# Attention with a linear context and a gated residual: the fold of the context on four corners of the array, context transposes in one visit, the gate inside the normed product, the residual on GpSimd

## The diff under test

- **Fold.** In all steps but the drain a product takes only its own batch's 64 rows of kctxT and foldT; batch 0 goes into bank small[0], batch 1 into small[1] (now two halves of one tile, small_pair), in an order that goes round the four combinations of batch and half of the columns. DVE reads both banks with one instruction.
- **Key transpose 0** stands ahead of the fold on PE. Its own wait is for the last key exponential, which counts on a semaphore of its own (k_done); its last two transposes wait for the context copy and the squared norms' copy. On ACT the last two key exponentials go ahead of the context copy (steps 2 to 15).
- **Context transposes.** Both batches in one visit after key transpose 2, alternating, one copy by DVE.
- **Gate.** DVE's normed product multiplies by the gate too; x plus yn is added on POOL at the start of the next step. DVE's second statistics move ahead of the reciprocals.
- **less_zero** of a step's weights moves one place up on DVE.

```diff
-        small = [st.enter_context(nc.psum_tensor(f"small{i}", [P, 512], F32)) for i in range(2)]
+        small_pair = st.enter_context(nc.psum_tensor("small_pair", [P, 2, 512], F32))
+        small = [small_pair[:, i, :] for i in range(2)]
...
+            def residual_added(k):
+                pool.wait_ge(yn_ready, k + 1)
+                pool.tensor_tensor(xall[:, k, :], xall[:, k, :], yn[:, :], ALU.add).then_inc(x1_done, 1)
...
+                if residual and at_least(p, 3):
+                    residual_added(p - 3)
...
+            residual_added(PAIRS - 3)
+            pool.wait_ge(ct_mm, PAIRS)
...
-                                   scale=-1.0, accum_out=ksum[:, k_slot(b, t):k_slot(b, t) + 1]).then_inc(k_exp, 1)
+                                   scale=-1.0, accum_out=ksum[:, k_slot(b, t):k_slot(b, t) + 1]).then_inc(k_done if (t, b) == (OT - 1, 1) else k_exp, 1)
...
                     squared_norms()
                     q_maxima()
+                    k_exps(3)
                     context()
                 else:
                     context()
                     q_maxima()
-                k_exps(3)
...
+                    if not drain:
+                        for t in range(OT):
+                            for b in range(2):
+                                for e in range(2):
+                                    last = pe.matmul(small[b][half(e), t * C:(t + 1) * C],
+                                                     kctxT[half(b), t * P + e * DH:t * P + (e + 1) * DH],
+                                                     foldT[half(b), b, 2 * t + e, :], start=True, stop=True)
+                        last.then_inc(m_mm, 1)
+                        return
...
-                    elif not combine:
-                        pe.wait_ge(k_exp, 8 * p + 8)
+                    else:
+                        pe.wait_ge(k_done, p + 1)
                     for slot in range(2 * OT):
                         b, ot = divmod(slot, OT)
+                        if combine and t == 0 and slot == 2 * OT - 1:
+                            pe.wait_ge(pool_consts, 2)
+                            pe.wait_ge(a_evac, r + 1)
+                            if residual:
+                                pe.wait_ge(ss_evac, r)
...
-                def ctx_transposed(b):
+                def ctx_transposed():
 
                     if not project:
                         return
                     pe.wait_ge(pool_consts, 2)
-                    if not combine:
+                    if combine:
+                        pe.wait_ge(m_evac, r + 1)
+                    else:
                         pe.wait_ge(fold_ready, 4)
-                    elif b:
-                        pe.wait_ge(m_evac, r + 1)
-                    elif residual:
-                        pe.wait_ge(ss_evac, r)
-                    else:
-                        pe.wait_ge(ct_evac, 2 * r + 2)
                     for t in range(NT):
-                        last = pe.transpose(small[1 - b][:, t * C:(t + 1) * C], ctx_raw[half(b), par, t * P:(t + 1) * P],
-                                            ident[half(b), half(b)])
+                        for b in range(2):
+                            last = pe.transpose(small[b][:, t * C:(t + 1) * C], ctx_raw[half(b), par, t * P:(t + 1) * P],
+                                                ident[half(b), half(b)])
                     last.then_inc(ct_mm, 1)
...
-                    pe.wait_ge(ct_evac, 2 * p + 1)
+                    pe.wait_ge(ct_evac, p + 1)
...
                 less_max(0)
+                k_transposed(0)
                 fold_context()
-                k_transposed(0)
                 spread_reciprocals(1)
                 q_logits(1)
                 less_max(1)
                 k_transposed(1)
                 spread_reciprocals(2)
-                ctx_transposed(1)
                 q_logits(2)
                 less_max(2)
                 k_transposed(2)
-                ctx_transposed(0)
+                ctx_transposed()
                 spread_reciprocals(3)
                 q_logits(3)
                 less_max(3)
...
-            def normed_output(r2):
-                dve.wait_ge(rn_mm, r2 + 1)
-                dve.wait_ge(y_evac, 2 * (r2 + 1))
-                bank = rn_bank(r2) if isinstance(r2, int) else small[0][:, :]
-                dve.tensor_tensor(yn[:, :], y0[:, :], bank, ALU.mult).then_inc(yn_ready, 1)
-
             def normed_and_gated(r2):
                 dve.wait_ge(rn_mm, r2 + 1)
                 dve.wait_ge(y_evac, 2 * (r2 + 1))
-                dve.wait_ge(x1_done, r2)
+                if at_least(r2, 1):
+                    dve.wait_ge(x1_done, r2)
                 dve.scalar_tensor_tensor(out=yn[:, :], in0=rn_bank(r2), scalar=gate_col[:, 0:1], in1=y0[:, :],
                                          op0=ALU.mult, op1=ALU.mult).then_inc(yn_ready, 1)
-
-            def gated(r2):
-                dve.wait_ge(yn_ready, r2 + 1)
-                dve.scalar_tensor_tensor(out=xall[:, r2, :], in0=yn[:, :], scalar=gate_col[:, 0:1],
-                                         in1=xall[:, r2, :], op0=ALU.mult, op1=ALU.add).then_inc(x1_done, 1)
...
+                    if drain:
+                        dve.tensor_tensor(fold[:, :, :], small[0][:, :].rearrange("o (s c) -> o s c", c=C),
+                                          kinv[:, 1 - par, :].unsqueeze(2).to_broadcast([P, 2 * OT, C]),
+                                          ALU.mult).then_inc(m_evac, 1)
+                        return
+                    dve.tensor_tensor(fold[:, :, :].rearrange("o (b t) c -> o b t c", b=2),
+                                      small_pair[:, :, 0:OT * C].rearrange("o b (t c) -> o b t c", c=C),
+                                      kinv[:, 1 - par, :].rearrange("o (b t) -> o b t", b=2).unsqueeze(3).to_broadcast(
+                                          [P, 2, OT, C]), ALU.mult).then_inc(m_evac, 1)
...
-                def context_rows(b):
-                    dve.wait_ge(ct_mm, 2 * p + 2 - b)
-                    dve.tensor_copy(ctxT[:, :, half(b)],
-                                    small[1 - b][:, 0:NT * C].rearrange("n (t c) -> n t c", t=NT)).then_inc(ct_evac, 1)
+                def context_rows():
+                    dve.wait_ge(ct_mm, p + 1)
+                    dve.tensor_copy(ctxT[:, :, :].rearrange("n t (b c) -> n b t c", b=2),
+                                    small_pair[:, :, 0:NT * C].rearrange("n b (t c) -> n b t c", c=C)).then_inc(ct_evac, 1)
...
+                    if at_least(p, 3):
+                        second_stats(p - 3)
                     reciprocals()
                     q_maxima(2)
                     k_maxima(2)
                     q_maxima(3)
-                    if at_least(p, 3):
-                        gated(p - 3)
                     k_maxima(3)
-                    if at_least(p, 3):
-                        second_stats(p - 3)
                 if drain:
-                    gated(p - 3)
+                    reciprocals()
                     second_stats(p - 3)
...
                     nibbles(p, *weights)
+                    less_zero(p, *weights, 0)
                 normalise(0)
                 bound_norms(r2)
                 folded()
                 normalise(1)
                 if weights:
-                    less_zero(p, *weights, 0)
-                context_rows(1)
+                    less_zero(p, *weights, 1)
                 normalise(2)
-                if weights:
-                    less_zero(p, *weights, 1)
-                context_rows(0)
+                context_rows()
                 normalise(3)
                 key_sums()
-                normed_output(r2)
+                normed_and_gated(r2)
```

57 lines of the change are left out of this document (24 added, 33 removed).

## The computation

```python
x = x + tanh(g_xattn) * attn(layernorm(x), ctx, ctx)     # x, ctx: (32, 64, 512)
x = x + tanh(g_ffn) * ffn(layernorm(x))

def attn(q, k, v):                                       # 8 heads of 64, per batch
    qh = softmax(einsum('bcn,oc->bon', q, Wq).reshape(b, 8, 64, -1), axis=-2) / 8
    kh = softmax(einsum('bcn,oc->bon', k, Wk).reshape(b, 8, 64, -1), axis=-1)
    vh = einsum('bcn,oc->bon', v, Wv).reshape(b, 8, 64, -1)
    context = einsum('bhdn,bhen->bhde', kh, vh)
    out = Wo @ einsum('bhde,bhdn->bhen', context, qh).reshape(b, 512, -1) + bo
    return out / norm(out, axis=1) * g * 8
```

## The kernel as it stood

| what | value |
|---|---|
| median of the runs | 672.38 us |
| the profiled execution's own time | 672.23 us |
| its span, first to last instruction | 670.2 us |
| busy: PE, DVE, ACT, POOL | 651.4, 581.7, 488.8, 257.4 us |
| TensorE clock granted | 0.994 of full (2.4 GHz) |
| one full step (key logits at 196.53 to the next at 220.84) | 24.31 us |

### One profiled run, no edit

How to read it: one execution, slowest core, us unless ns; L and a number is a source line. 1 busy time by engine, 2 the same in 40 slices (tenths; PEclk the granted TensorE clock), 3 DMA queues, 4 the chain that set the end, 5 groups by cost and what they waited for, 6 DMA issues and landing times.

```text
span 670.2 us, 14346 instructions
## 1 busy us (share of the span) xinstructions
PE 651.4 (97%) x5097; PEld 342.9 (51%) x5097; DVE 581.7 (87%) x819; ACT 488.8 (73%) x860; POOL 257.4 (38%) x352
## 2 busy tenths in 40 slices
PE   7899999999999999999999999999999999999996
PEld 5554564555465465456456454444544544454443
DVE  7777898898898898889889749899999899988996
ACT  4786777677677678678677665788877887777775
POOL 6312323214223223232235373565444444444442
PEclk9999999999999999999999999999999999999998
DMA  4112312421430320221220000000001000000102
GB/s 118 36 32 77 99 50 57 101 64 41 100 90 13 101 80 6 85 81 32 57 81 24 6 8 3 1 1 1 1 16 48 1 0 33 33 0 5 43 17 63
DMA packets 30619, 28.58 MB, mean 43 GB/s; under 512 B 18623, under 2 KB 20810, under 8 KB 30578
## 3 DMA queue, kind: packets, MB, share of 16 engines
q1 hardware_dynamic: 28170, 27.37, 14.8%
q10 hardware_dynamic: 2408, 0.70, 0.4%
HBM read 22.06 MB, written 4.23 MB: 39 GB/s over the span
## 4 chain that ended last, share of the span: by engine, by line
PE 87%; ACT 5%; DVE 4%; issue 1%; POOL 1%; DMA 1%; SPq 1%; DVEq 0%; POOLq 0%
PE small L1061 8%; PE pair L1344 8%; PE pair L1133 8%; PE small L1027 7%; PE pair L1345 7%; PE pair L1013 6%; PE pair L1358 6%; PE pair L1367 6%; PE small L1045 4%; ACT eq L674 4%; PE small L1344 4%; PE pair L1158 4%; PE small L1345 4%; PE pair L992 3%; PE small L1099 3%; PE pair L1143 2%
## 5 line engine op out<-in xcount | busy, mean ns | idle before, releaser
L1747 DVE SCALAR_TENSOR_TENSOR acc<-pair,scale_T,acc 128x512 f32<-128x512 f32 (+1 forms) x176 | 126.7, 747 | 12.2 <-ACT acc L809 6.4
L835 ACT ACTIVATE pair<-pair,rescale 128x512 f32<-128x512 f32 x119 | 74.9, 656 | 39.4 <-PE pair L1367 39.4
L1358 PE MATMUL pair<-in_hi,d_int 128*128 128x512 f32 (+1 forms) x176 | 100.8, 575 | 0.4 <-ACT in_hi L824 0.4
L1367 PE MATMUL pair<-in_lo,d_int 128*128 128x512 f32 (+1 forms) x176 | 100.3, 573 | 0.0
L665 ACT ACTIVATE ek<-pair,kneg 128x512 f32<-128x512 f32 x128 | 86.4, 682 | 19.0 <-DVE kneg L1607 19.0
L1344 PE MATMUL pair<-ek,w_gu 128*128 128x512 f16 (+1 forms) x235 | 91.1, 388 | 1.0 <-DVE acc L1747 0.7
L1345 PE MATMUL pair<-ekT,w_gu 128*128 128x512 f16 (+1 forms) x235 | 89.1, 379 | 0.0
L573 POOL TENSOR_TENSOR inter<-act_gate,acc 128x512 f32<-128x512 f32 (+1 forms) x43 | 54.9, 1277 | 87.6 <-ACT act_gate L817 87.6
L1612 DVE TENSOR_TENSOR eq<-eq,pair 128x1024 f32<-128x1024 f32 x64 | 77.7, 1215 | 11.1 <-PE pair L1118 10.8
L1602 DVE TENSOR_REDUCE qmax<-pair 128x16 f32<-128x1024 f32 x64 | 78.2, 1221 | 8.6 <-PE pair L992 7.5
L1607 DVE TENSOR_REDUCE kneg<-pair 128x2 f32<-128x1024 f32 x64 | 77.9, 1217 | 0.9 <-PE pair L1013 0.7
(11 more groups left out here) (198 smaller groups left out, 1331.6 us busy)
## 6 DMA issues: line engine op xcount, KB each, us to landing
xall<-in_x SPq DMA_DIRECT2D x16, 256.0 KB, 2.7
ctx_raw<-in_ctx SPq DMA_DIRECT2D x16, 256.0 KB, 3.0
out_x<-xall SPq DMA_DIRECT2D x16, 256.0 KB, 2.0
zero<-zeros_plus SPq DMA_DIRECT2D x8, 344.0 KB, 5.2
packed<-in_L_ffn_gate_qweight SPq DMA_DIRECT2D x4, 688.0 KB
packed<-in_L_ffn_up_qweight SPq DMA_DIRECT2D x4, 688.0 KB
packed<-in_L_ffn_down_qweight SPq DMA_DIRECT2D x10, 256.0 KB
zero<-zeros_plus SPq DMA_DIRECT2D x5, 256.0 KB, 4.6
```

The source lines that it names most:

```text
L1358: pe.matmul(z_bank[nt], d_int[0:w, it, nt * P:(nt + 1) * P], in_hi[0:w, n % 2, :], start=it == 0, stop=False, skip_group_check=True)
L1367: pe.matmul(z_bank[nt], d_int[0:w, it, nt * P:(nt + 1) * P], in_lo[0:w, n % 2, :], start=False, stop=True, skip_group_check=True).then_inc ...
L1747: dve.scalar_tensor_tensor(out=acc[0:w, n % 2, m, :], in0=gu_bank[(8 * n + job) % 3][0:w, :], scalar=scale_T[0:w, it, 4 * m + g:4 * m + g ...
```

## Measured

The edit saved 0.77% of the run time.

The changed kernel takes **666.51 us** (median of 4 runs, 665.41 to 668.30), the kernel before 671.88 on the same chip: ratio **0.9923**, interval 0.9907 to 0.994. The forecast was 666.0, in a range of 663.8 to 672.0. The profiled execution took 665.41 us, its span fell from 670.2 to 663.5.

The account below looks back on a forecast made before the run. PE, with 87% of the chain, was taken to bound the stretch before the second query product; the fold's 0.44 us saved in 14 steps gives 6.2 us, so 672.23 becomes 666.0 us, range 663.8 to 672.0.

Parts of the forecast that it names:

- The place: Query part: PE work removed ahead of the second query product counts in full; behind it, ACT's exponentials cover it.
- worth nothing: PE work taken out after the second query product (214.00), beside ACT's exponentials, was said to save no time.
- The size: Fold on PE: 1.08 us falls to 0.64, bounded by 0.54 and 1.28.
- the first rival: Fold on PE: corners don't run four at a time, fold stays near 1.08, 672.2 us; chance 0.11.
- The saving: Fold's 1.08 less 0.64: 0.44 us in each of 14 steps, 6.2 us in all.
- The floor: Second query product: PE's saving comes through up to 0.78 us a step, until ACT's first query exponential ends (213.2).
- more than forecast: Fold at 0.54 or less, second query product nearing ACT's limit: up to 10.9 us, 661.3 us; chance 0.06.
- The key exponentials: ACT's last two, pulled forward by edits on DVE and ACT, are ready at 211.8, 0.3 us before PE needs them.
- The slower rival: First key transpose on PE waits for key exponentials still ending at 212.78: +0.30 in 14 steps, 676.4 us; chance 0.10.
- Costed at nothing: Context transposes' single visit, residual on POOL, gate on DVE, earlier zero-point subtraction: covered by other work, no time counted.
- the 0.5 I gave it: Step 1, ACT order unchanged: its transpose loses cover and may eat its gain; counted zero, within 0.5 us.

Follow-up runs that it names:

- run 1: Changed kernel with the fold alone back in its old form (128 rows, two column strips, one bank): 673.07 us, ratio 1.0011.
- run 6: Changed kernel with its visit of context transposes done twice over: 666.12 us, ratio 0.9913.
- Run 7: Changed kernel with half of the fold's products left out, that part of the result not computed: 666.11 us, ratio 0.991.
- run 2: Kernel before with only the four-corner fold, in its old place ahead of the first key transpose: 669.78 us, ratio 0.9959.
- run 3: Changed kernel with ACT's context copy back ahead of the last two key exponentials: 679.83 us, ratio 1.0114.
- run 5: Changed kernel with gate and residual back on DVE and the first zero-point subtraction back behind the second normalisation: 670.10 us, ratio 0.997.
- run 4: Changed kernel with gate and residual back on DVE, second statistics behind the key maximum, no residual on POOL: 678.32 us, ratio 1.0101.
- run 10: Changed kernel with later spreadings behind their query products, first key product ahead of the query-maxima product, step 1's fold ahead of its key transpose: 674.50 us, ratio 1.0036.
- run 12: Changed kernel with first spreading before first query product, half the fold behind second key transpose, DVE subtractions and fold copy behind normalisations, step 1's fold earlier: 663.98 us.
- run 8: Changed kernel with later spreadings behind their query products, and DVE's second zero-point subtraction and context copy moved ahead of normalisations: 673.66 us, ratio 1.0022.
- run 9: Changed kernel with later spreadings behind their query products, DVE reordered, and the step's first key product ahead of its query-maxima product: 674.42 us, ratio 1.0041.
- run 11: Changed kernel with only the step's first key product moved ahead of its first product for the query maxima: 675.85 us, ratio 1.0072.

## Review

### Why the prediction was right, and where its steps were not

**The place.** That of PE's time in the query part only what lies ahead of the second query product counts held on both sides: run 1 (fold back, everything lost) and run 6 (transposes doubled behind it, nothing lost). One reading under it was wrong. The prediction has the chain on an exponential in each of the three distances, but in the step of the earlier trace rows it is on one in one of the three alone (217.46). From the second product to the third the chain of before lies on PE, with the first context transposes (0.24 at 216.09) in it. Taking them out brought that distance from 2.22 to 2.20 only, so PE was the later there by 0.02, and "worth nothing" came out nearly right by that narrow margin.

**The size.** 0.64 us for the fold was close to the 0.62 of the chain. The four corners of the array do run at once, four starts within 20 ns, so the first rival is out. The pace that the Trainium skill gives, in TensorE: Matmul & The Clock Gate (the section on why the gap is 56 ns), would have made it 0.80, an estimate from the page. The trace does not agree with that pace where neighbours lie in different corners: 32 records take 0.62 here, 19 ns each. Run 7 gives 0.46 for 16 against 0.69 for 32, so 14 ns for each further record.

**The saving.** Forecast 0.44 a step, measured 0.42 to 0.43. In the chain it is made of three terms, two of which I did not price: the fold lost 0.46, the key transpose 0.16, and the spreading behind the fold gained 0.19. Pieces of the chain run from end to end, so part of the last two is where a neighbour ends. From start to start in the timelines the fold has 1.08 before (212.08 to 213.16) and 0.66 now (209.32 to 209.98); that is the 0.42, and the groups around it come to the same in sum. The array changes shape ahead of the fold and behind it in both kernels. By the medians the whole gain is 5.4 us for 6.2 forecast; the missing part is step 1's 0.25, the 0.02 a step and the scatter of the runs.

**The floor, wrong.** I let PE's saving through up to 0.78 us, to the end of ACT's first exponential. ACT's exponential did end where I had it, 208.93 + 1.02 = 209.95, 2.49 us behind the first query product. The step that failed is the path I left out. The second spreading writes the banks that DVE's first normalisation reads, and the order of PE names that wait (q_norm). The normalisation ends at 209.92, within 0.1 of the fold's end (210.01 in the chain), and the spreading and then the second query product stand behind it. It cannot start much earlier, since it waits for PE's first spreading (208.27 + 0.39 = 208.66, start at 208.70). Run 7 shows that a fold of half the work shortens the distance by not a hundredth. So the rival of "more than forecast", 661.3 us, could not happen by any fold, and the forecast's 0.44 was nearly all that was to be had. That the fold's end and the limit fall together was not foreseen; that the limit took nothing from the forecast is luck.

**The key exponentials.** Forecast ready 0.3 us ahead of need, measured 0.23. Runs 2, 3 and 5 show that it takes both moves, ACT's order and the gate away from DVE, to let the fold's gain through. The slower rival's mechanism was right and its price too low: 676.4 forecast, 679.83 in run 3, where ACT's order and not DVE makes the exponentials late. They end there as the rival had it, 2.05 us behind the first query product for 2.06. But PE starts the transpose 0.15 us behind that, where the rival has 0.02, and from that start to the second query product it takes 1.61, where the rival's numbers leave 1.50.

**Costed at nothing.** True for the visit (run 6, and the 0.02 above), the residual on POOL, the first half (14.19) and the drain: from the last full step's first query product to the end of the span it takes 289.2 us before and 288.9 now, that step's 0.42 less 0.1. Too simple for DVE: I wrote that subtracting the zero points early fills a wait, and counted the gate's departure only for the key maximum. Runs 4 and 5 show that the two hang together: the early subtraction with the gate still on DVE costs some 8 us (678.32 against 670.10), the gate's place itself 0.33 a step (3.19 for 2.86). Step 1 lost 0.25 us, inside the 0.5 I gave it, for the reason I gave; runs 10 and 12 get 0.4 back.

Not tried: the drain by itself.

### What to carry to other kernels

Price a group of small matrix products by its rounds over the array's corners, with a fixed part (here 0.23 us and 14 ns a record), not by products. Before a saving on one engine is counted, list what every other engine releases at the same point: here PE, DVE and ACT let go within 0.1 us of each other, and the next gain (run 12) came from moving PE's and DVE's work together. A reorder that looks free on the engine it is on is to be followed to the next step's start: the tries of runs 8 to 10 won 0.3 us in one place and lost some 0.7 in the next.

### What the runs showed of the hardware that was not expected

- Four 64 x 64 products in the four corners take no longer a round than two of 128 x 64 did: in the trace's single records the rounds lie 58 ns apart in both kernels (the first two 106), and the four starts of a round 7 ns apart.
- The group that follows the fold is dearer in the chain, whichever it is: the key transpose 0.65 us behind the fold and 0.49 ahead of it, the spreading 0.47 behind the fold and 0.28 behind the key transpose. In single records the next group's first start comes 0.15 us (before) and 0.19 us (now) behind the fold's last, where the array changes shape, and 0.03 from key transpose to spreading in the step of before, where it does not. What the change of shape costs by itself no run separates.
- PE took up a key transpose 0.15 us after the reading of the exponential's sum had ended (run 2, and the same in runs 3 and 4), so such a hand-over is not free on a path of 0.4 us.
- DVE's copy of 64 elements a row, 0.19 us alone, ends only 0.05 us after POOL's 1.28-us elementwise product when the two overlap: up to 0.98 us (run 11; run 9 the same). So a delay of one engine can cost time on the other.
